# A tree of experts: the four upper levels as dense products with one-hot selection, the two lowest by gathered rows in two halves

**Profiler page.** How to read it: one execution, slowest core, us unless ns; L and a number is a source line. 1 busy time by engine, 2 the same in 40 slices (tenths; PEclk the granted TensorE clock), 3 DMA queues, 4 the chain that set the end, 5 groups by cost and what they waited for, 6 DMA issues and landing times. The chain is left out here.

```text
span 4058.0 us, 58828 instructions
## 1 busy us (share of the span) xinstructions
PE 3007.9 (74%) x19113; PEld 2385.3 (59%) x19113; DVE 2309.3 (57%) x6887; ACT 1952.5 (48%) x4297; POOL 866.6 (21%) x631
## 2 busy tenths in 40 slices
PE   4888886797791116999999973766999999925355
PEld 1555553664571114999999961454888888824344
DVE  4555553514414433888888855315888888745453
ACT  1444442332224424777777730215777777625355
POOL 1000000101003420000000000005666666534341
PEclk9999997797695557999999985878999999957677
DMA  3434330010003443111111000134111111068864
GB/s 92 102 93 101 89 78 5 2 39 7 14 30 127 142 120 120 42 42 47 49 42 42 29 6 11 34 85 138 59 56 54 60 58 61 15 173 212 199 181 116
DMA packets 193822, 301.34 MB, mean 74 GB/s; under 512 B 18433, under 2 KB 143722, under 8 KB 193050
## 3 DMA queue, kind: packets, MB, share of 16 engines
q1 hardware_dynamic: 168986, 209.68, 18.0%
q0 software_dynamic: 24576, 88.44, 8.6%
HBM read 214.87 MB, written 40.82 MB: 63 GB/s over the span
## 5 line engine op out<-in xcount | busy, mean ns | idle before, releaser
L720 POOL TENSOR_TENSOR sb_p<-sb_side_rows,sb_mask_rows 112x500 f32<-112x500 f32 x384 | 509.3, 1367 | 1535.8 <-DMA sb_mask_rows<-mask 1361.3
L746 DVE TENSOR_TENSOR sb_pt_lo<-ps,sb_pt_hi 125x448 fp32r<-125x448 f32 x800 | 496.0, 620 | 254.2 <-ACT sb_pt_hi L679 253.6
L679 ACT ACTIVATE sb_pt_hi<-ps 125x448 fp32r<-125x448 f32 x800 | 434.5, 543 | 343.0 <-PE ps L591 341.0
L685 ACT ACTIVATE sb_p<-sb_p,sb_less_max 112x500 f32<-112x500 f32 (+1 forms) x768 | 548.3, 714 | 94.6 <-DVE sb_less_max L765 94.6
L591 PEld LDWEIGHTS ps<-sb_ident,sb_p 112*125 112x125 f32 x3200 | 464.2, 188 | 99.4 <-issue 58.0
L591 PE MATMUL ps<-sb_ident,sb_p 112*125 112x112 f32 x3200 | 476.6, 271 | 26.7 <-DVE sb_pt_lo L746 24.4
L579 PE MATMUL ps<-sb_ct_hi,sb_q_hi 128*112 128x500 f32 (+2 forms) x896 | 382.8, 427 | 61.3 <-DVE sb_ct_lo L733 39.7
L2157 PE MATMUL ps<-sb_weighed,sb_ident 112*112 112x128 f32 x1536 | 218.8, 295 | 266.3 <-ACT sb_weighed L2143 260.9
L2157 PEld LDWEIGHTS ps<-sb_weighed,sb_ident 112*112 112x112 f32 x1536 | 190.2, 189 | 295.0 <-ACT sb_weighed L2143 294.6
L580 PE MATMUL ps<-sb_ct_hi,sb_q_lo 128*112 128x500 f32 (+2 forms) x896 | 326.2, 364 | 0.0
L581 PE MATMUL ps<-sb_ct_lo,sb_q_hi 128*112 128x500 f32 (+2 forms) x896 | 325.8, 364 | 0.0
(11 more groups left out here) (291 smaller groups left out, 5470.5 us busy)
## 6 DMA issues: line engine op xcount, KB each, us to landing
sb_keys<-sb_k_high SPq DMA_DIRECT2D x128, 187.5 KB, 3.8
sb_raw<-ctx SPq DMA_DIRECT2D x32, 750.0 KB
qk<-sb_qk_a SPq DMA_DIRECT2D x8, 1792.0 KB, 6.6
sb_q_lo<-qk SPq DMA_DIRECT2D x32, 448.0 KB, 3.3
sb_raw<-ctx1T SPq DMA_DIRECT2D x16, 778.0 KB, 5.6
sb_w<-f_w SPq DMA_DIRECT2D x48, 256.0 KB, 2.9
sb_ct<-ctxT SPq DMA_DIRECT2D x16, 750.0 KB, 4.5
sb_keys<-sb_k_low SPq DMA_DIRECT2D x64, 187.5 KB, 4.0
```

What stands on the lines that cost most here:

```text
L679: act.activation(pt_hi[b][:], ps[0:KT, TURN_BANK + s % 2, 0:QW], ACT.Copy).then_inc(sg["pt_high"], 1)
L685: act.activation(p[u][:, k0:k1], p[u][:, k0:k1], ACT.Exp, bias=less_max[:, u:u + 1], accum_out=part_sum[:, g % 2, r, j:j + 1]).then_inc(sg ...
L720: pool.tensor_tensor(p[slot_of(g, r)][:, k0:k1], side_rows[:, hp, k0:k1], mask_rows[:, k0:k1], ALU.add).then_inc(sg["biased"], 1)
L746: dve.tensor_tensor(pt_lo[b][:], ps[0:KT, TURN_BANK + s % 2, 0:QW], pt_hi[b][:].bitcast(F32), ALU.subtract).then_inc(sg["pt_low"], 1)
```

**Starting point.**

| what | before |
|---|---|
| time, median of three runs | 4073.16 us (4069.85 to 4082.01) |
| the profiled execution's own time | 4059.8 us |
| its span in the profile | 4058.0 us |
| TensorE (PE) busy | 3007.9 us (74%) |
| VectorE (DVE) busy | 2309.3 us (57%) |
| ScalarE (ACT) busy | 1952.5 us (48%) |
| GpSimd (POOL) busy | 866.6 us (21%) |
| bytes by software DMA (the gathers) | 88.44 MB |

**Reference program.**

```python
scores = jnp.einsum('bhqd,bhkd->bhqk', Q, K) * scale
attn = jax.nn.softmax(scores, axis=-1)
out = jnp.einsum('bhqk,bhkd->bhqd', attn, V)
```

```python
logits = x @ W_in.T + b_in
act4 = jax.nn.gelu(logits, approximate=False).reshape(B, P, G, FAN)
decisions = jnp.argmax(act4, axis=-1)
...
for d in range(DEPTH):          # DEPTH = 5
    moves = take_along_axis(decisions, current[..., None], axis=2)[..., 0]
    next_platform = platform + FAN ** d
    current = next_platform + FAN * (current - platform) + moves
    nodes.append(current)
    platform = next_platform
mask = sum(one_hot(n, G) for n in nodes)
new_logits = (act4 * mask[..., None]).reshape(B, HID) @ W_out.T
```

**Patch.** The tree stage computes its levels 0 to 3 for all their nodes: 85 nodes a tree. Their rows are loaded during the norm ahead of the stage, input weights are transposed by TensorE, and the logits of all 85 x 4 x 4 columns are products with the transposed input. At each of these levels VectorE marks the chosen node by comparing its number with a count, multiplies and sums to get its four logits, computes gelu and the next node as before, and writes the masked gelu over the logits. All masked values are then transposed and multiplied with the output rows on TensorE. Levels 4 and 5 gather rows as before, now in two halves of 16 slots, with an index, a gelu chain and a descent for each half. PSUM holds the sum in two banks in place of eight, and the loops over levels are written out. In the first attention VectorE reads the maxima of a slot ahead of making the low part of the keys. The mask stage, whose stored parts nothing reads, is dropped.

The diff, in which the removed lines of the tree stage and the part of the gelu chain that is the same on a slice are left out:

```diff
-def stage_norm(c, src, dst, dst_t=None, affine=None):
+def stage_norm(c, src, dst, dst_t=None, affine=None, early=()):
...
+                for into, of in early:
+                    sp.dma_start(into, of).then_inc(sg["early_loaded"], DMA)
+                if early:
+                    sp.wait_ge(sg["early_loaded"], len(early) * DMA)
...
                 def run(n, k):
                     if n == -2 and k == NT - 1:
                         finish_preparing()
+                    if 0 <= n + 1 < B:
+                        for i in max_at(k):
+                            read_max(n + 1, i)
                     if k_at(k) is not None and 0 <= n + 2 < B:
                         low(n + 2, k_at(k))
                     if 0 <= n + 1 < B:
-                        for i in max_at(k):
-                            read_max(n + 1, i)
                         if k == MAX_SLOTS - 1:
                             gather_max(n + 1)
                         if k == NT - 1:
...
-def stage_mask(c):
...
     with ExitStack() as st:
         sb = alloc(c, st)
         z = sb("z", [TP, PAIRS, D])
...
+        W = PAIRS * TREE_P
+        ROW = 2 * FAN * D + FAN
+        IN, BIAS, OUT = 0, FAN * D, FAN * D + FAN
+        TOP = 4
+        NODES = (FAN ** TOP - 1) // 3
+        PF = TREE_P * FAN
+        row = sb("row", [128, W, ROW])
+        zt = row[:, W // 2 + 2, 0:TOK]
+        top_out = sb("top_out", [NODES, TREE_P, FAN * D])
+        logits = sb("logits", [TP, PAIRS, TREE_P, FAN, NODES])
+        early = row[0:NODES, 0:TREE_P, 0:OUT]
+        rows_of = d_rows = c.dram["tree_rows"].rearrange("(p n) r -> n p r", p=TREE_P)
+        stage_norm(c, c.x, z, zt, early=((early, rows_of[0:NODES, :, 0:OUT]), (top_out[:], d_rows[0:NODES, :, OUT:ROW])))
         nc, d, sg = c.nc, c.dram, c.stage("tree")
...
+        ps = c.ps
+        HALVES = 2
+        HT, HWN = PAIRS // HALVES, W // HALVES
+        WEIGHED = 3
         SEEN = 4
+        Y_BANK = 6
+        BLOCKS = [(0, 6), (6, 11), (11, 16)]
+        w_in = row[:, TREE_P:TREE_P + 2, :].rearrange("p s r -> p (s r)")[:, 0:PF * NODES].rearrange(
+            "p (k n) -> p k n", n=NODES)
+        bias = row[0:TP, TREE_P + 2:TREE_P + 4, :].rearrange("p s r -> p (s r)")[:, 0:PF * NODES].rearrange(
+            "p (k n) -> p k n", n=NODES)
+        picked = row[0:TP, TREE_P + 4:TREE_P + 12, :].rearrange("p s r -> p (s r)")
+        is_node = row[0:TP, W // 2:W // 2 + 2, :].rearrange("p s r -> p (s r)")[:, 0:W * FAN ** (TOP - 1)].rearrange(
+            "p (w n) -> p w n", w=W)
+        count = sb("count", [TP, 128])
         node = sb("node", [TP, PAIRS, TREE_P])
         index = sb("index", [TP, PAIRS, TREE_P], U32)
         platform = sb("platform", [TP, PAIRS, TREE_P])
         fan_less = sb("fan_less", [TP, W, FAN])
...
         prod = sb("prod", [TP, 2, FAN, D])
         weighed = [sb(f"weighed{n}", [TP, FAN, D]) for n in range(WEIGHED)]
+        turned = [sb(f"turned{n}", [NODES, FAN, TP]) for n in range(2)]
         logit = sb("logit", [TP, W, FAN])
...
+        gel = [sb(f"gel{n}", [TP, W, FAN]) for n in range(2)]
+        mag, frac, poly, half_sq, eq = (sb(k, [TP, W, FAN]) for k in ("mag", "frac", "poly", "half_sq", "eq"))
         best = sb("best", [TP, W])
...
         move = sb("move", [TP, PAIRS, TREE_P])
+        def level_nodes(level):
+            first = (FAN ** level - 1) // 3
+            return slice(first, first + FAN ** level)
+        def whole():
+            return slice(0, W)
+        def part(hh):
+            return slice(HWN * hh, HWN * (hh + 1))
+        def pairs_of(ws):
+            return slice(ws.start // TREE_P, ws.stop // TREE_P)
+        def round_of(level, hh):
+            return level if level < TOP else TOP + (level - TOP) * HALVES + hh
+        ROUNDS = round_of(DEPTH, HALVES - 1) + 1
+        def gather_no(level, w):
+            return (level - TOP) * W + w
+        def y_of(t):
+            return ps[0:TP, Y_BANK + t // 4, (t % 4) * D:(t % 4 + 1) * D]
         with nc.Block() as block:
             @block.sync
             def _(sp):
...
             @block.gpsimd
             def _(pool):
...
+                for level in range(TOP, DEPTH + 1):
+                    for hh in range(HALVES):
+                        pool.wait_ge(sg["index_ready"], round_of(level, hh) - TOP + 1)
+                        if level == TOP and hh == 1:
+                            pool.wait_ge(sg["masked"], TOP)
+                        for w in range(HWN * hh, HWN * (hh + 1)):
+                            if level > TOP and w % SEEN == 0:
+                                pool.wait_ge(sg["weighed_made"], gather_no(level - 1, w + SEEN))
+                            t, p = w // TREE_P, w % TREE_P
+                            pool.indirect_dma_start(
+                                row[0:TP, w, :], None, d["tree_rows"],
+                                bass.IndirectOffsetOnAxis(ap=index[:, t, p:p + 1], axis=0)).then_inc(sg[f"row_{w}"], DMA)
             @block.scalar
             def _(act):
...
+                act.wait_ge(sg["w_in_turned"], 1)
+                for i, (b0, b1) in enumerate(BLOCKS):
+                    act.activation(w_in[:, b0:b1, :], ps[:, i, 0:(b1 - b0) * NODES].rearrange("p (k n) -> p k n", n=NODES),
+                                   ACT.Copy).then_inc(sg["w_in_ready"], 1)
+                def exponent(level, hh, ws):
+                    r = round_of(level, hh)
+                    act.wait_ge(sg["exponent"], r + 1)
+                    act.activation(poly[:, ws, :], poly[:, ws, :], ACT.Exp).then_inc(sg["exp_done"], 1)
+                def weigh(level, hh):
+                    act.wait_ge(sg["gelu_ready"], round_of(level, hh) + 1)
+                    for w in range(HWN * hh, HWN * (hh + 1)):
+                        g = gather_no(level, w)
+                        if g >= WEIGHED:
+                            act.wait_ge(sg["weighed_added"], g - WEIGHED + 1)
                         for f in range(FAN):
...
+                            last = act.activation(weighed[g % WEIGHED][:, f, :], row[0:TP, w, OUT + f * D:OUT + (f + 1) * D],
+                                                  ACT.Copy, scale=gel[level % 2][:, w, f:f + 1])
+                        last.then_inc(sg["weighed_made"], 1)
+                for level in range(TOP):
+                    exponent(level, 0, whole())
+                for w in range(W):
+                    act.wait_ge(sg["masked_turned"], w + 1)
+                    if w >= 2:
+                        act.wait_ge(sg["top_added"], w - 1)
+                    act.activation(turned[w % 2][:].rearrange("n f t -> n (f t)"), ps[0:NODES, w % 2, 0:FAN * TP],
+                                   ACT.Copy).then_inc(sg["turned_ready"], 1)
+                for level in range(TOP, DEPTH + 1):
+                    for hh in range(HALVES):
+                        exponent(level, hh, part(hh))
+                        weigh(level, hh)
             @block.tensor
             def _(pe):
...
+                for i, (b0, b1) in enumerate(BLOCKS):
+                    for k in range(b0, b1):
+                        p, f = divmod(k, FAN)
+                        last = pe.transpose(ps[:, i, (k - b0) * NODES:(k - b0 + 1) * NODES],
+                                            row[0:NODES, p, IN + f * D:IN + (f + 1) * D], c.ident[0:NODES, 0:NODES])
+                last.then_inc(sg["w_in_turned"], 1)
+                for i, (b0, b1) in enumerate(BLOCKS):
+                    for k in range(b0, b1):
+                        p, f = divmod(k, FAN)
+                        last = pe.matmul(ps[0:TP, 3 + i, (k - b0) * NODES:(k - b0 + 1) * NODES],
+                                         row[0:NODES, p, BIAS + f:BIAS + f + 1].to_broadcast([NODES, TP]),
+                                         c.ident[0:NODES, 0:NODES], start=True, stop=True)
+                last.then_inc(sg["bias_spread"], 1)
                 for t in range(PAIRS):
...
+                    pe.matmul(y_of(t), c.ident[0:TP, 0:TP], c.x[:, t, :], start=(t % 4 == 0), stop=False,
                               skip_group_check=True)
...
+                pe.wait_ge(sg["w_in_ready"], len(BLOCKS))
+                for t in range(PAIRS):
+                    if t == 1:
+                        pe.wait_ge(sg["bias_ready"], 1)
+                    if t >= 2:
+                        pe.wait_ge(sg["logits_read"], len(BLOCKS) * (t - 1))
+                    for i, (b0, b1) in enumerate(BLOCKS):
+                        last = pe.matmul(ps[0:TP, 3 * (t % 2) + i, 0:(b1 - b0) * NODES], zt[:, t * TP:(t + 1) * TP],
+                                         w_in[:, b0:b1, :], start=True, stop=True)
+                    last.then_inc(sg["logits_full"], 1)
+                def add_top(w):
+                    t, p = w // TREE_P, w % TREE_P
+                    pe.wait_ge(sg["turned_ready"], w + 1)
+                    for f in range(FAN):
```

(173 more changed lines are left out.)

13 lines of the change are left out of this document (removed).

**Predicted.** The tree stage was taken as a chain of six levels with little overlap. Savings of 190 us there, 10 for the mask stage and 30 for the maxima gave 4073 - 230 = 3843; predicted 3840 us, range 3785 to 3895.

**Outcome.** Faster: a run takes 6.3% less time than it did.

| | before | after |
|---|---|---|
| time, median | 4072.38 us (4 runs) | 3818.46 us (4 runs, 3813.36 to 3823.56) |
| ratio | | 0.9372, 95% interval 0.9351 to 0.9394 |
| profiled execution: its own time, span | 4059.8, 4058.0 us | 3823.56, 3821.8 us |
| bytes by software DMA (the gathers) | 88.44 MB | 29.48 MB |

Beside another set of runs of the kernel before, on another occasion, the changed kernel took 3812.38 us against 4066.16 us: 0.9379 (0.9359 to 0.9399). The medians in the table differ by 254 us, the two spans by 236: the profiled execution of the kernel before ran 12.6 us under its median, that of the changed kernel 5.1 us over its own.

What follows compares the result with a forecast made beforehand.

Steps and rivals of the forecast that it cites:

- the one forecast: Tree stage, six levels: 295 us against 485 before, 190 us saved, by taking four levels out of the gathers.
- little overlaps across levels: Tree stage before the change: each level is a chain, six equal levels in 485 us, 81 us each.
- the first gather starts about 110 us later than the old one: Tree stage: set-up, small operations and selection of four dense levels delay the gathers by about 110 us.
- The set-up: Tree stage, ahead of the dense levels: transposed input and weights, logits of all 85 nodes, about 35 us.
- the four chains of small operations: Dense levels of the tree stage: about 11 us of small operations at each of four levels.
- the selection: Dense levels: 30 us; the widest level has two passes of 8192 columns, 8 to 11 us each.
- The step that was mis-sized: Gathered levels in halves: weighing starts about 80 us after the index, two levels end about 185 us after it.
- turning the masked values and adding them: TensorE: 256 operations of about 280 ns, 70 us, under level four's gathers, but holding ScalarE.
- reading the maxima first: First attention: returns about half of VectorE's 99.7 us idle before the low part, 30 us.
- The mask stage: Dropping its load, two small operations and store saves about 10 us.
- The way to slower that was named: Wide selections and unoverlapped turning run several times longer, earlier maxima delay the keys: 4100 us; chance of slower 0.02.

**Why the prediction was right.**

The time, 3818 us, lies within the range and 22 us under the likeliest value of 3840. The main cause is the one forecast: the tree stage. With the tree's change alone the kernel took 3834.67 us against 4055.41, 220.7 us less.

Within the tree, two causes. The larger: four gathered levels of 75.4 us each, in which the DMA engines moved rows for some 60 us and stood still for 12 or more, became dense work in SBUF and PSUM. With the dense levels but without the halves the tree took 315.0 us against 502.8 before, 188 us less. In that run the last border, level five and the tail took 14, 60 and 46 us, against 12, 61 and 47 before, so the loops written out and the smaller PSUM sum, which no run has alone, show no gain there.

The forecast that little overlaps across levels is not what the trace before shows: level five's rows began to move while ScalarE was still weighing level four's. The sum did not suffer, since it took the old levels from their measured 485 us.

The forecast was that the first gather starts about 110 us later than the old one; counted from the norm, the index came at 114.6 us in place of 8.3, 106 later. That these lie so close is in part luck. The set-up took 42 us beyond those 8.3 where 35 was forecast, 9 of them with VectorE idle while the rows of the 85 nodes were still being loaded; the four chains of small operations took 34 us where 44 was forecast. Only the selection came as forecast (31 us for 30; 8.7 us for a pass over 8192 columns, forecast 8 to 11).

The smaller cause is the halves. Without them the kernel took 3848.47 us, against 3815.9 on the same chip with them (there with the widest masking cut into pieces, which runs as long as the changed kernel): 33 us. The traces of the tree say 34 us (315.0 to 280.8), or 44 against another execution of the same tree code (271.1 us). Halves do not speed up a gather (232 to 281 GB/s at a full DMA share with them, 242 to 296 without); they take away the standstill of the DMA engines between levels (14 us) and shorten the tail after the last landing (46 to 27 us).

The step that was mis-sized is that weighing starts about 80 us after the index and that two levels end about 185 us after it. Measured were 58 and 157 us; these 28 us, with the 4 of the earlier index, make the tree 222 us where 190 was forecast. Of the 28 us 22 lie ahead of weighing, nearly all in turning the masked values and adding them. That was forecast at 70 us, as 256 operations of TensorE at 280 ns each, in a row, and took 49 us (3664.6 to 3713.4). ScalarE copies once for every eight of these operations, four transposes and four products, and its copies show their price:

```profile
3671.52 0.54 ACT L2185 ACTIVATE sb_turned<-ps 85x448 f32<-85x448 f32 x1 [1.91 <-PE ps L2235]
3673.97 0.54 ACT L2185 ACTIVATE sb_turned<-ps 85x448 f32<-85x448 f32 x1 [1.91 <-PE ps L2235]
...
3686.41 0.54 ACT L2185 ACTIVATE sb_turned<-ps 85x448 f32<-85x448 f32 x1 [0.72 <-PE ps L2235]
3687.67 0.54 ACT L2185 ACTIVATE sb_turned<-ps 85x448 f32<-85x448 f32 x1 [0.72 <-PE ps L2235]
```

Eight operations took 2.45 us while the granted clock was 0.50 and 1.26 us when it was 1.00: 0.16 us each at the higher one. The 280 ns are near the mean duration of a record in the profile (295 ns in the row before), and records overlap: in the 10 us from 3686 stand 97 of them, whose medians are 258 ns (transposes, one record each) and 273 ns (products, two records each). The stretches of these 30 us (start:end, length, busy us and count of TensorE, its weight loads, VectorE, ScalarE, GpSimd, then granted clock, DMA share, GB/s):

```profile
3666.00:3676.00 10.00, 10.00 (x50) 9.80 (x50) 3.75 (x32) 2.35 (x5) 7.56 (x9) 0.50 0.98 257
3676.00:3686.00 10.00, 10.00 (x73) 10.00 (x72) 4.69 (x40) 3.24 (x6) 7.56 (x9) 0.74 1.03 258
3686.00:3696.00 10.00, 10.00 (x97) 10.00 (x96) 5.28 (x45) 4.32 (x8) 7.56 (x9) 1.00 1.04 246
```

The rest of the step held: turning lay under the gathers and kept ScalarE, and weighing began 1.2 us after its last copy had ended, while level four's second half was still landing.

The other way round, reading the maxima first was forecast at 30 us, half of an idle time, and gave about 9 (the next stage began at 639.5 us in place of 648.2). TensorE waited 21 us less for VectorE but 13 us more for the queries' DMA, which follows the keys, whose low part is now made later: a wait was passed on. The mask stage was forecast at 10 us, from no row, and gave 10.8. With both put back the kernel took 18.8 us more (3834.67 us against 3815.9 on the same chip, again with the masking in pieces), where the forecast said 40. The tree's 32 us too few and the maxima's 21 us too many offset each other in part, which is luck, and brings the time nearer to 3840 us than the steps were.

The way to slower that was named did not come: the wide passes ran at their column count, and turning lay under the gathers. It is at the edge, though: when the first gather was done 8 us sooner, the time stayed (3812.75 against 3812.38 us). The DMA engines then waited for slots, since weighing, which frees them, comes after the turning on ScalarE.

**What to carry to other kernels.**

A level of a tree whose rows all fit on chip is worth computing for all nodes as long as that costs less than the gather it replaces: here 26 us on average, set-up included, against 56 us for a gathered level in halves and 75 us for one done whole. The average hides the growth: without set-up levels one, two and three took 11, 15 and 31 us, as their passes have four times the columns at each level. A dense level four would have two passes of four times 8.7 us and two of 8.7 us beside its chain of 8.5 us, some 96 us by this estimate, and would lose. Where a loop gathers, computes and gathers again, read the DMA share at the border of two rounds; a share of 0.00 there is what halves can give back, with part of the last tail. Read an operation's price from how many end in a stretch of time, not from the mean duration of its records, and before moving work ahead of a wait ask which wait is next behind it.

**What the runs showed of the hardware.**

GpSimd's first gather took 9.37 us where the others took 0.93. It ended 1 us after a VectorE instruction of 8.7 us with two inputs in SBUF, the mask of level three, which began just ahead of it:

```profile
3655.83 8.68 DVE L2325 TENSOR_TENSOR sb_logits<-sb_row,sb_gel 112x8192 f32<-112x8192 f32 x1
3656.11 9.37 POOL L2152 DMA_INDIRECT sb_row<-tree_rows,sb_index  x1 [144.88 <-DVE sb_index L2293]
```

With that instruction cut into 16 pieces the first gather took 1.37 us, the second 1.32 and the next five, still beside the pieces, 0.92 or 0.93. So it is not slow for being the first: it waits while one such long instruction runs. No run has an instruction of that length with one input there, so that the two inputs are the reason is not shown. The Trainium skill, "SBUF — State Buffer", section "Who interferes with whom", says that a VectorE instruction with two SBUF inputs contends with a GpSimd instruction that reads SBUF. The Trainium skill says there too that a probe did not show `tensor_tensor` stalling a DMA, and infers that this is because `tensor_tensor` takes only the read interface and the making of descriptors needs the write interface. This gather, which reads its index from SBUF, was held; which of its accesses waited is not shown.

TensorE's clock was granted at 0.50 (1.2 GHz) while it idled through the 64 us of dense levels, and for the first 10 us of turning after it; in the third 10 us of turning it was 1.00. With one dense level, where the turned matrices have one row, it stayed at 0.50 for 80 us in which TensorE was busy without a gap by its records (80.00 of 80 us), and turning took nearly twice as long (89 us against 49). Why it did not rise there was not tried.
